# A one-core adaLN + mixture-of-experts kernel: prologue split piece by piece, expert layer in two halves

## The chip, the cores and the metric

One core of one Trainium2 chip runs the whole program. The metric is device time in microseconds (us) of one execution, the median of several. TensorE is PE (PEld its weight loads), VectorE is DVE, ScalarE is ACT, GpSimd is POOL, SyncE is SP, which in this kernel only issues DMAs and waits.

## The reference, cut to what matters

```python
# layer 0, 8 sequences of 1024 steps, 512 features
gate = sigmoid(h @ Wh.T + z_t @ Wz.T + b);  h = tanh(h * (1 - alpha) + gate * z_t)   # scan, h starts as cond
x = x + int8_linear(hs)                       # 512 x 512, one scale for all of hs
# layer 1
d = rsqrt(einsum('bi,io->bo', ys * ys, w * w) + eps);  y = einsum(x * ys, w) * d
probs = softmax(rmsnorm(y) @ router_w.T + router_b)      # 8 experts, each takes its top 1024 of 8192 tokens
ye = gelu(xe @ fc1.T + b1) @ fc2.T + b2                  # 512 -> 2048 -> 512 for each expert
x = x + scatter_add(ye * gates) / gate_sums
```

## The kernel before, in words

Float32 products are made of half-precision ones: each matrix is scaled by a power of two, its high part is rounded to fp16 (`*_hi`, done by ACT or DVE) and the rest is its low part (`*_lo`); a product is hi*hi + hi*lo + lo*hi. The kernel has five stages, and the engines are coupled by semaphores alone. Each engine executes its own program in the order in which it is written.

**Prologue.** SP issues loads of `wh`, `wz` (1 MB each), the gate bias, the first state `h0` and `alpha`; then seven auxiliary loads (`mod_w`, its transpose, the router and others), then the first two blocks of x. DVE waits for the five loads (L1213), takes the largest absolute weight, and hands it to POOL (`partition_all_reduce`, L1617), since one power-of-two scale holds over all partitions. DVE scales the gate bias and splits it into three bf16 parts (L1228 to L1231), scales both weights whole (L1233, L1234), rounds them (L1235, L1236) and makes the low parts (L1237, L1238). PE first computes the sums for `d` twice: 16 fp32 products in one layout (L700) and four in another (L705). Once the split is complete it does the 84 products of the first block of x and the bias (`x_products`, L560, L564), 16 fp32 products for the routing table (L717) and 16 fp32 products of `wh` and `h0` (L725). POOL splits the first two blocks of x into bf16 parts (`pool_split`, L1596 to L1602).

**Scan.** 1024 steps in 128 blocks of 8. A step is 48 products of `wh` with the state (L522), a sigmoid on ACT (L814), a multiply-add scan on DVE (L1078), a tanh on ACT (L820, L824), and the new low part on DVE. Behind the 48 products PE does 10 or 11 x-products of the next block. SP loads x two blocks ahead (`load_block`); each load waits for three counters of earlier blocks. Small jobs for later stages (`dve_tops`, `act_mod_hi`) sit at chosen steps of blocks 0 to 5.

**Dense layer and routing.** After it, 30 rounds of bisection find each expert's threshold (L1412 to L1426); DVE uses their waits to take maxima of the first expert's weights (`EARLY_MAX`, from round 10). Then DVE computes the scales (`w_scale(0, 0)`, L1187 and L1381 to L1389), builds the first expert's token list (L1490 to L1495, products L641), and POOL gathers the tokens' rows by indirect DMA.

**Experts.** For each of 8 experts, PE transposes eight chunks of 128 gathered rows (`pe_xe_t`, L633); ACT and DVE turn each chunk to a high and a low part (L971, L1397). First layer: 32 groups of 12 products (L667). Group j covers row block f = j // 2 and token half j % 2. ACT applies gelu (L982), DVE makes the high and low parts of `mid` (L1523, L1526). Before the second layer (L685, eight chunks of 48 products) PE waits for all 32 groups of `mid`:

```python
nc.tensor.wait_ge(mid_ready, (e + 1) * (2 * F))
nc.tensor.wait_ge(w_lo_ready, (2 * e + 2) * F)
```

For the first expert, all eight chunks are transposed ahead of the first layer, in two banks in turn, and the second expert's list is built in the same stretch: PE runs list product n just ahead of group 2n + 2, and DVE makes its operands just behind group 2n.

## Time and profile before

| | us |
|---|---|
| median of 3 runs (3646.74 to 3648.18) | 3647.01 |
| the profiled execution: its own time | 3650.16 |
| the profiled execution: span from first to last instruction | 3648.3 |
| prologue, until the first product of the scan | 48 |
| scan, until the last block's products | about 1780 |
| dense layer and routing, until the first expert's first product | about 400 |
| eight experts, until the end | about 1420 |

PE is busy 3428.2 us of the span (94%), DVE 2322.4 (64%), ACT 1671.5 (46%), POOL 225.3 (6%). The useful reading is the chain of waits: it follows the last instruction back, at each step to what released it. A row of it is a start time, a duration and the instruction or wait that filled this time. The table gives the stages by the start times of that chain.

### The profile page before, as it was taken

What the parts mean: (1) busy time and instruction counts of PE and PEld (TensorE: products, weight loads), DVE (VectorE), ACT (ScalarE), POOL (GpSimd) and SP (SyncE); (2) the same over time, 40 slices, a digit from 0 to 9 for tenths busy, and PEclk for the clock granted to TensorE, in tenths of its full rate; (3) what the DMA queues carried; (4) which work ended last, traced back from release to release, by engine and by line L of the source; (5) the groups of instructions that cost most, each with busy time, mean ns of one, the idle gap of its engine ahead of it and who ended that gap; (6) DMA issues with size and microseconds to landing.
All of it is one profiled execution on the core that took longest, in us unless ns stands there. A gap on an engine that the chain in (4) does not pass through costs nothing.

```text
span 3648.3 us, 170133 instructions
## 1 busy us (share of the span) xinstructions
PE 3428.2 (94%) x69009; PEld 2424.8 (66%) x69009; DVE 2322.4 (64%) x9218; ACT 1671.5 (46%) x7881; POOL 225.3 (6%) x183
## 2 busy tenths in 40 slices
PE   7999999999999999999999935999999999999999
PEld 6899999999999999999845522444444444444444
DVE  6666666666666666666566677666666666666561
ACT  2555555555555555555567723323323333323230
POOL 1000000000000000000000000111111111010101
PEclk9999999999999999999999967999999999999999
DMA  2000000000000000000035422232222222222211
GB/s 83 11 9 10 9 10 10 9 10 9 10 9 9 10 9 10 9 10 10 17 130 180 173 105 73 73 81 67 75 69 72 72 70 72 69 75 67 76 55 24
DMA packets 118171, 177.86 MB, mean 49 GB/s; under 512 B 75305, under 2 KB 75305, under 8 KB 109234
## 3 DMA queue, kind: packets, MB, share of 16 engines
q1 hardware_dynamic: 99378, 126.25, 9.8%
q0 software_dynamic: 18688, 50.34, 6.5%
q8 instruction: 50, 0.82, 0.1%
q14 instruction: 55, 0.45, 0.0%
HBM read 126.20 MB, written 50.35 MB: 48 GB/s over the span
## 4 chain that ended last, share of the span: by engine, by line
PE 85%; ACT 5%; DVE 5%; issue 3%; DMA 2%; DVEq 0%; ACTq 0%; POOLq 0%; SPq 0%; POOL 0%
PE bank L522 39%; PE bank L685 18%; PE bank L667 18%; PE bank L564 5%; PE bank L609 3%; ACT arena L814 3%; ACT arena L820 1%; DMA arena<-x_feat_dram 1%; PE bank L633 1%; PE bank L582 1%; DVE arena L1412 1%; DVE arena L1492 0%; PE bank L622 0%; PE bank L641 0%; ACT arena L982 0%
## 5 line engine op out<-in xcount | busy, mean ns | idle before, releaser
L522 PE MATMUL bank<-arena 128*128 128x32 f16 x49152 | 1405.2, 177 | 52.7 <-ACT arena L820 3.1
L522 PEld LDWEIGHTS bank<-arena 128*128 128x128 f16 x49152 | 1302.8, 96 | 173.0 <-ACT arena L820 123.1
L1078 DVE TENSOR_TENSOR_SCAN bank<-arena 128x32 f32<-128x32 f32 x2048 | 477.4, 233 | 522.7 <-ACT arena L814 511.2
L685 PE MATMUL bank<-arena 128*128 128x512 f16 x3072 | 677.9, 380 | 2.2 <-DVE arena L1526 2.2
L667 PE MATMUL bank<-arena 128*128 128x512 f16 x3072 | 670.6, 380 | 4.1 <-issue 4.1
L814 ACT ACTIVATE arena<-bank 128x16 f32<-128x16 f32 x2048 | 382.5, 187 | 634.9 <-PE bank L522 634.3
L667 PEld LDWEIGHTS bank<-arena 128*128 128x128 f16 x3072 | 298.4, 97 | 369.3 <-issue 10.8
L685 PEld LDWEIGHTS bank<-arena 128*128 128x128 f16 x3072 | 296.0, 97 | 359.2 <-issue 5.2
L564 PE MATMUL bank<-arena 128*128 128x64 bf16 x10240 | 464.8, 192 | 0.2 <-issue 0.2
L1086 DVE TENSOR_TENSOR arena<-arena 128x16 f16<-128x16 f32 x2048 | 360.8, 176 | 137.6 <-ACT arena L824 0.5
L820 ACT ACTIVATE arena<-bank 128x16 f16<-128x16 f32 x2048 | 378.9, 185 | 141.0 <-DVE bank L1078 0.6
L982 ACT ACTIVATE arena<-bank,arena 128x512 f32<-128x512 f32 x256 | 199.3, 778 | 471.2 <-PE bank L667 427.3
L824 ACT ACTIVATE arena<-bank 128x16 f32<-128x16 f32 x2048 | 369.3, 180 | 0.0
L564 PEld LDWEIGHTS bank<-arena 128*128 128x128 f16 x10240 | 366.2, 97 | 0.3 <-issue 0.3
L1088 DVE TENSOR_TENSOR arena<-arena 128x16 f32<-128x16 f32 x2048 | 346.9, 169 | 0.0
L1556 DVE SCALAR_TENSOR_TENSOR arena<-bank,arena 128x512 f32<-128x512 f32 x64 | 48.1, 752 | 314.6 <-PE bank L685 314.6
L971 ACT ACTIVATE arena<-bank,arena 128x128 f16<-128x128 f32 x256 | 72.7, 367 | 360.2 <-PE bank L633 360.0
L965 ACT ACTIVATE arena<-arena 128x512 f16<-128x512 f32 x256 | 165.8, 717 | 98.9 <-DVEq L1390 98.9
L609 PE MATMUL bank<-arena 128*128 128x512 f16 (+1 forms) x1536 | 201.0, 285 | 6.9 <-DVE arena L1151 5.7
L1523 DVE TENSOR_SCALAR arena<-arena 128x512 f16<-128x512 f32 x256 | 124.6, 487 | 125.1 <-ACT arena L982 123.2
L1526 DVE SCALAR_TENSOR_TENSOR arena<-arena 128x512 f16<-128x512 f32 x256 | 192.6, 752 | 9.1
L1406 DVE SCALAR_TENSOR_TENSOR arena<-arena 128x512 f16<-128x512 f32 x256 | 177.4, 747 | 5.9 <-ACT arena L965 5.9
(204 smaller groups left out, 2277.5 us busy)
## 6 DMA issues: line engine op xcount, KB each, us to landing
arena<-fc_t_dram SPq DMA_DIRECT2D x64, 1024.0 KB, 9.2
arena<-x_scan_dram SPq DMA_DIRECT2D x128, 128.0 KB, 2.2
arena<-x_feat_dram POOLq DMA_DIRECT2D x16, 1024.0 KB, 6.7
out_dram<-arena SPq DMA_DIRECT2D x64, 256.0 KB, 2.1
xn_rows<-arena SPq DMA_DIRECT2D x64, 256.0 KB, 2.1
arena<-d_dram SPq DMA_DIRECT2D x1, 2048.0 KB, 8.5
arena<-fc_b_dram SPq DMA_DIRECT2D x8, 256.0 KB, 9.7
arena<-wh_t_dram SPq DMA_DIRECT2D x1, 1024.0 KB
```

The lines of the kernel that those rows point to most:

```text
L522: ins = nc.tensor.matmul(step_sums(par, m, s), w[:, k, m * P:(m + 1) * P], step_states(h, k), start=False, stop=False, skip_group_check=True)
L564: nc.tensor.matmul(sums(par, m, 0, SB * B), w[:, k, cols], xparts[par][:, part, k, :], start=False, stop=False, skip_group_check=True)
L609: ins = nc.tensor.matmul(dst, x_operand(b, half, s, hx, k), weights[:, hw, k, :], start=(k == 0 and (hx, hw) == PARTS[0]), stop=(k == K - ...
L667: ins = nc.tensor.matmul(banks[4 + j % 4][:, :], fc1_hl[:, a, f, k, :], xe_t[:, b, k, half * 512:(half + 1) * 512], start=(k == 0 and (a, ...
L685: ins = nc.tensor.matmul(banks[2 + c % 2][:, :], mid[:, a, f, c * P:(c + 1) * P], fc2_hl[:, b, f, :], start=(f == 0 and (a, b) == (0, 0)), ...
L814: nc.scalar.activation(gate[:, j * HC:(j + 1) * HC, 1].rearrange("p (k b) -> p k b", b=B), pre(par, j, s), ACT.Sigmoid, scale=unscale).the ...
L820: nc.scalar.activation(h_hi_flat[:, j * HC:(j + 1) * HC], v, ACT.Tanh).then_inc(hi_ready, 1)
L824: nc.scalar.activation(hring_flat[par][:, s, j * HC:(j + 1) * HC], v, ACT.Tanh).then_inc(h_ready, 1)
L982: nc.scalar.activation(mid_f32[j % 4], banks[4 + j % 4][:, :], ACT.Gelu, bias=fc1_bias[par][:, j // 2:j // 2 + 1], scale=scales[:, 4:5]).t ...
L1078: v.tensor_tensor_scan(step_v(j).rearrange("p c w -> p (c w)"), gate[:, c, :].rearrange("p c w -> p (c w)"), zl[par][:, s, c, :].rearrange ...
L1086: v.tensor_tensor(h_lo_flat[:, c], hr, h_hi_flat[:, c], ALU.subtract).then_inc(lo_ready, 1)
L1088: v.tensor_tensor(nxt, hr, leak[:, c], ALU.mult).then_inc(lh_ready, 1)
```

## The change

- **Weights** come first, in four loads of half a matrix. The gate bias, `h0`, `alpha` and the first two blocks of x are issued from ACT's queue. The buffers of the prologue move to another part of the region of states, and `mod_t` and what the routing table needs move to rows that the scan writes last.
- **Maxima** are taken for each of the four parts as it lands. POOL runs one `partition_all_reduce` on a zero at its very start, and the real one where it was. The split of the first two blocks moves from POOL to ACT and DVE.
- **Split.** The weights are no longer scaled in place. ACT rounds scale * w to fp16 in eight pieces, and DVE makes the low part of each piece in one operation. The bias is split unscaled and multiplied by a row that holds the scale instead of ones; `h0` is scaled by itself.
- **PE's prologue** is the 4 bias products, the 16 fp32 products of `wh` and the scaled `h0`, and the other 80 x-products once the pieces are there.
- **Moved into the scan:** the sums for `d` (block 0, two products a step), the square root (ACT, block 1), the reciprocal, the routing table's 16 fp32 products (block 2, two a step), the copy of the table and the index tables (DVE, blocks 1 to 3). The second layout of `d` goes; `d_dram` is written instead by four DMAs of single fp32 elements, between `load_block(5)` and `load_block(6)` on SP.
- **Routing:** maxima from round 5, the scale's steps two a round from round 24.
- **First expert:** four of eight chunks ahead of the first layer, in four banks; the others ahead of groups 4 to 7. List product n stands ahead of group 5 + 2n.
- **Halves:** group j is row block j % 16 and token half j // 16. The second layer waits for the first 16 groups, and at its fifth chunk for all 32.

The diff, cut to its core (semaphores, region layout and repeated forms left out):

```diff
-            for dst, src in ((wh, wh_t), (wz, wz_t), (gb_row[0:1, :], gate_bias), (h0, cond_t),
-                             (alpha_sb, alpha)):
-                sp.dma_start(dst, src).then_inc(loaded, 16)
+            for n, (dst, src) in enumerate(W_PARTS):
+                sp.dma_start(dst, src).then_inc(w_in[n], 16)
...
+            for n in range(2, 6):
+                load_block(n, n % 2)
             sp.wait_ge(d_row_ready, 1)
-            sp.dma_start(d_dram, d_flat[0:B, 0:H]).then_inc(d_row_stored, 16)
-            sp.wait_ge(d_row_stored, 16)
+                for k in range(K):
+                    sp.dma_start(d_dram.rearrange("b (k p) -> k p b", k=K)[k], d_t[:, k]).then_inc(d_row_stored, 16)
+            sp.wait_ge(d_row_stored, 16 * K)
...
-        def pe_block(n, par, more=True):
+        def pe_d_sums(which):
+            for i in which:
+                m, k = i // K, i % K
+                ins = nc.tensor.matmul(banks[6][:, m * B:(m + 1) * B], mod_sq[:, k, m * P:(m + 1) * P], ysq[:, k, :],
+                                       start=(i == 0), stop=(i == K * K - 1), skip_group_check=True)
...
+        def pe_block(n, par, more=True, d_sums=False, route=False):
...
+                    pe_d_sums(range(2 * s, 2 * s + 2))
...
+                    pe_route(range(2 * s, 2 * s + 2))
...
-            for f in range(F):
-                if first:
+            for j in range(2 * F):
+                half, f = j // F, j % F
+                if first and half == 0:
                     nc.tensor.wait_ge(w_lo_ready, f + 1)
+                if first and j in LATE_XE_AT:
+                    pe_xe_t(0, LATE_XE_AT[j])
+                if first and j in SECOND_LIST_AT:
+                    pe_list(1, SECOND_LIST_AT[j], in_fc2, LIST_BANK[1])
...
-            nc.tensor.wait_ge(mid_ready, (e + 1) * (2 * F))
+            nc.tensor.wait_ge(mid_ready, e * (2 * F) + F)
             nc.tensor.wait_ge(w_lo_ready, (2 * e + 2) * F)
             for c in range(CT):
+                if c == CT // 2:
+                    nc.tensor.wait_ge(mid_ready, (e + 1) * (2 * F))
...
+        SECOND_LIST_AT = {5 + 2 * n: n for n in range(LN)}
+        LATE_XE_AT = {4 + n: CT // 2 + n for n in range(CT // 2)}
...
             pe.wait_ge(parts_in, 16 * 3)
-            x_products(0, range(X_PRODUCTS))
+            pe.wait_ge(w_scaled, 1)
+            x_products(0, range(0, X_PRODUCTS, X_EACH))
             for m in range(K):
                 for k in range(K):
                     nc.tensor.matmul(sums(0, m, 0, B), wh[:, k, m * P:(m + 1) * P],
-                                     h0[:, k, :], start=False, stop=False, skip_group_check=True)
+                                     h0_scaled[:, k, :], start=False, stop=False, skip_group_check=True)
+            pe.wait_ge(xparts_ready, 1)
+            pe.wait_ge(split_ready, K)
+            x_products(0, [i for i in range(X_PRODUCTS) if i % X_EACH])
+            pe.wait_ge(split_ready, 2 * K)
+            pe_block(0, 0, d_sums=True)
+            pe_block(1, 1)
+            pe_block(2, 0, route=True)
...
+        EARLY_MAX = {5 + f: f for f in range(F)}
+        EARLY_RED, EARLY_SCALE = 5 + F, 24
...
-            act_block(1, 1, unscale)
+            act_block(1, 1, unscale, d_root_at=1)
...
+            for n, (raw_part, hi_part, lo_part) in enumerate(((wz, wz_hi, wz_lo), (wh, wh_hi, wh_lo))):
+                for k in range(K):
+                    v.wait_ge(w_part_hi, n * K + k + 1)
+                    v.scalar_tensor_tensor(lo_part[:, k], raw_part[:, k], small[:, 0:1], hi_part[:, k],
+                                           ALU.mult, ALU.subtract).then_inc(split_ready, 1)
...
+            pchain(g.memset(small[:, 62:63], 0.0))
+            pchain(g.partition_all_reduce(small[:, 63:64], small[:, 62:63], P, ABSMAX))
             pchain(g.memset(ident, 0.0))
```

## Rows read from the trace of the kernel before

**Rows 1.** The page: the chain that ended last, by engine.
```profile
PE 85%; ACT 5%; DVE 5%; issue 3%; DMA 2%; DVEq 0%; ACTq 0%; POOLq 0%; SPq 0%; POOL 0%
```

**Rows 2.** The chain of waits, 0 to 80 us: start, us, what.
```profile
9.18 2.29 DVE arena L1213
...
13.86 4.64 issue
...
36.38 1.07 PE bank L564 x20
...
40.23 3.60 PE bank L717 x32
43.83 4.43 PE bank L725 x32
48.26 1.29 PE bank L522 x48
```

**Rows 3.** POOL's timeline, 0 to 20 us: start, us, instruction, idle before it.
```profile
11.40 0.28 POOL L1608 TENSOR_SCALAR_AFFINE_SELECT arena<-arena 128x128 f32<-128x128 f32 x1 [10.34 <-issue]
...
18.50 0.41 POOL L1617 PARTITION_ALL_REDUCE arena<-arena  x1 [5.83 <-issue]
```

**Rows 4.** Instructions of line 1625, POOL's next all-reduce, which ran at 71.0.
```profile
L1625 POOLq MODIFY_POOL_CONFIG  x2: 11/11/11, 37.1 to 37.1; - x2
```

**Rows 5.** The timeline of all engines, 0 to 48 us.
```profile
6.90 4.06 SPq L450 DMA_DIRECT2D arena<-x_scan_dram  x2
...
18.10 7.00 PE L700 MATMUL bank<-arena 128*128 128x8 f32 x32 [18.10 <-DVEq L1221]
...
20.36 0.41 DVE L1230 CAST arena<-arena 1x512 bf16<-1x512 f32 x1
...
23.14 0.68 DVE L1231 TENSOR_TENSOR arena<-arena 1x512 f32<-1x512 f32 x1
```

**Rows 6.** The page's DMA issues: count, KB each, us to landing.
```profile
arena<-d_dram SPq DMA_DIRECT2D x1, 2048.0 KB, 8.5
```

**Rows 7.** What L522, the scan's products, sat idle for: us, times.
```profile
  ACT arena L820: 126.1, 705
```

**Rows 8.** ACT's timeline where softmax's exponential follows a copy.
```profile
2126.54 1.28 ACT L953 ACT_TABLE_LOAD   x1
2127.83 0.63 ACT L953 ACTIVATE arena<-arena 128x512 f32<-128x512 f32 x1
```

**Rows 9.** The chain of waits, start of the first expert.
```profile
2213.19 1.13 PE bank L633 x4
2214.34 1.15 ACT arena L971 x4
...
2226.72 4.67 PE bank L667 x12
...
2288.18 41.46 PE bank L667 x192
```

**Rows 10.** PE's timeline behind the first expert's first layer.
```profile
2331.81 0.66 PE L633 MATMUL bank<-arena 128*128 128x128 f32 x4 [2.18 <-DVE arena L1526]
```

**Rows 11.** Waits of PE, 2340 us to the end: us, times, longest.
```profile
PE bank L633 <- DVE arena L1526: 14.5, 6, 2.5
...
PE bank L685 <- DVE arena L1526: 2.2, 1, 2.2
```

**Rows 12.** The chain of waits, second and third expert, between the layers.
```profile
2507.25 1.11 PE bank L633 x4
2508.36 11.58 PE bank L685 x48
2519.94 0.44 PE bank L633 x4
...
2683.31 10.39 PE bank L685 x48
```

**Rows 13.** DVE's timeline, last low parts of fc2 weights, second expert.
```profile
2502.08 1.41 DVE L1406 SCALAR_TENSOR_TENSOR arena<-arena 128x512 f16<-128x512 f32 x2
```

More of the change, by code:

```diff
@@ L224, in adaln_ffn_kernel @@
         xn_rows = nc.dram_tensor("xn_rows", [T, H], f32, kind="Internal").ap()
-        loaded = sem("loaded")
+        w_in = [sem(f"w_in{n}") for n in range(4)]
+        bias_in = sem("bias_in")
+        state_in = sem("state_in")
+        w_scaled = sem("w_scaled")
+        w_part_hi = sem("w_part_hi")
         dve_step = sem("dve_step")
@@ L672, in pe_expert @@
-            nc.tensor.wait_ge(mid_ready, (e + 1) * (2 * F))
+                if first and j in LATE_XE_AT:
+                    pe_xe_t(0, LATE_XE_AT[j])
+                if first and j in SECOND_LIST_AT:
+                    pe_list(1, SECOND_LIST_AT[j], in_fc2, LIST_BANK[1])
+                if f == 0:
+                    nc.tensor.wait_ge(xtr_moved, e * CT + (half + 1) * (CT // 2))
+                if not (first and j < 4):
+                    nc.tensor.wait_ge(mid_f32_ready, e * (2 * F) + j - 3)
@@ new lines, in pe_expert @@
+                if j == 3 and more:
+                    nc.tensor.wait_ge(got_ready, 1 if first else e + 2)
+                for k in range(K):
+                    for a, b in PARTS:
+                        ins = nc.tensor.matmul(banks[4 + j % 4][:, :], fc1_hl[:, a, f, k, :],
+                                               xe_t[:, b, k, half * 512:(half + 1) * 512],
+                                               start=(k == 0 and (a, b) == (0, 0)),
+                                               stop=(k == K - 1 and (a, b) == (1, 0)))
@@ L768, in _ @@
                 pe_list(0, n, in_mid_f32, LIST_BANK[0])
-            for c in range(CT):
+            for c in range(CT // 2):
                 pe_xe_t(0, c)
@@ L1005, in _ @@
                 w_hi(0, f, 0)
-            for c in range(CT):
+            for c in range(CT // 2):
                 move_xe(0, c)
@@ L1025, in dve_part, with dve_d, dve_tables @@
                 v.tensor_tensor(xparts[par][:, 2], xres, xparts[par][:, 1], ALU.subtract).then_inc(xparts_ready, 1)
+        def dve_d(slot):
+            v = nc.vector
+            if slot == 0:
+                v.wait_ge(aux_root, 1)
+                v.reciprocal(d_t, d_t).then_inc(d_row_ready, 1)
+            elif slot == 1:
+                v.wait_ge(d_row_ready, 1)
+                for k in range(K):
+                    ins = v.tensor_tensor(g_t[:, k], bc(d_t[:, k, :, None], [P, B, E]),
+                                          bc(rnw[:, k, None, :], [P, B, E]), ALU.mult)
+                ins.then_inc(aux_ready, 1)
+            else:
+                v.wait_ge(aux_done, 2)
+                v.tensor_copy(route_sb.rearrange("p k n -> p (k n)"), banks[7][:, 0:K * B * E]).then_inc(route_in, 1)
+        def dve_tables(slot):
+            v = nc.vector
+            if slot == 0:
+                v.wait_ge(iota_ready, 4)
+                v.tensor_copy(iota_p, iota_i)
+                v.tensor_copy(iota_c, iota_i[:, 0:CT])
+                v.tensor_copy(tile_b, tile_i)
+                v.tensor_copy(row_b, row_i)
+            else:
+                chain(v.tensor_scalar(near_i, apart_i, E - 1, None, ALU.bitwise_and))
+                v.tensor_scalar(same_e, near_i, 0.0, None, ALU.is_equal)
+                chain(v.tensor_scalar(later, apart_i, float(P), None, ALU.is_gt))
+                chain(v.tensor_tensor(before_e, same_e, later, ALU.mult))
         def dve_tops(slot):
@@ L1390, in w_scale @@
                 v.sem_inc(scale_ready, 1)
+            def w_scale(e, layer):
+                for _ in w_scale_parts(e, layer):
+                    pass
             def xe_lo(e, c):
@@ L1578, in _ @@
                 w_lo(0, 0, f)
-                if f >= F - CT:
-                    xe_lo(0, f - (F - CT))
+                if f == FIRST_XE_AT:
+                    for c in range(CT // 2):
+                        xe_lo(0, c)
             dve_expert(0, 0)
```

319 lines of the change are left out of this document (152 added, 167 removed).

## The prediction, made before the changed kernel was run

> **What bounds the kernel now.** I read the page first. PE is on the chain that ended last for 85% of the span [rows 1], so three things can pay: time before PE's long stages start, time in which PE waits inside them, and products taken away. I then followed the chain of waits stage by stage and looked only where its rows are not PE.
>
> In the prologue nearly nothing is PE until 36 us. DVE's first maximum starts at 9.18, when the loads are there; then the chain stands 4.64 us in "issue" until POOL's all-reduce at 18.50 [rows 2, 3]; then DVE's bias split and six whole-matrix operations; then PE's 12 us of products until the scan starts at 48.26 [rows 2]. The reader should see that POOL's two long idle times, 10.34 and 5.83 us, have nothing that released them: the instruction was there and did not start [rows 3].
>
> In the scan PE waits for the tanh 126.1 us over 1024 steps, 0.12 us a step [rows 7]. A step is 1.74 us (about 1780 us for 1024), PE is full, and what is added to a step lengthens it. In the expert stage the first expert's first 16 groups are slow: its first layer starts at 2226.72, and the 16 groups that run back to back start only at 2288.18 [rows 9]. And each expert has a hole of 2.2 to 2.4 us between its layers, where PE waits for the last low part of `mid` [rows 10, 11].
>
> **The change, part by part.** The sum is made against the profiled execution, 3650.16 us, which lies 3.15 above the median of 3647.01.
>
> *Start of the scan.* The new path is: largest weight, all-reduce, scale, then PE. I first time POOL, because its program now has an all-reduce ahead of the affine select. The all-reduce was late by 5.83 us behind the iotas and the affine select by 10.34 us behind a memset [rows 3]. The next all-reduce, after other kinds of instruction, has again a pool configuration ahead of it [rows 4], so I read the idle times as a load of code at each change of kind, and the new order has three changes instead of two before the scale. From 1.1 us: 5.8 + 0.4 for the all-reduce on a zero, 10.3 for the affine select, 1.3 for it and the iotas, 5.8 + 0.4 for the real one: 25.1 us, against 18.9 before. Bounds: if a load once made stays, the last 5.8 is gone (19.3); if each change costs the 10.34 of the dearer row, it is 34.
>
> From the all-reduce's end to the first bias cast before were 1.4 us (18.91 to 20.36) [rows 3, 5]; four scale steps and two short operations take that again: scale ready at 26.5. Then PE: the 4 bias products, 0.2; 32 passes of `wh` and `h0`, which have the shape of L700 from an idle PE and so cost its 7.0 [rows 5], not the 4.43 of L725 [rows 2]; 80 x-products at 1.07 for 20, 4.3 [rows 2]. Under these 11.5 us lie ACT's eight pieces and DVE's eight at about 0.7 each [rows 13], done after some 6.5, and DVE's square of `mod_w` (2.3, as the whole-matrix maximum of rows 2), the block maxima and the int8 cast, done after about 12; the first step wants DVE at 12.7. The scan starts at 38.0 instead of 48.26: **-10.3**.
>
> GPSIMD Engine Reference, section 2.1, in the Trainium skill says that the first call of a freshly loaded POOL kernel costs about 6 us more, counted from the configuration. The 5.83 of the all-reduce agrees and the 10.34 does not; by it the sum for POOL would be 21.2 instead of 25.1, and the time 3.9 lower.
>
> *Moved into the scan.* The sums for `d` and the routing table are 32 passes each. L717 ran 32 in 3.60 [rows 2]; 0.12 us a step hides 1.0 of it over 8 steps [rows 7], 2.6 is left, twice: **+5.2**. If they fall wholly into a shadow it is 0; at the pace of L725 and with nothing hidden it is 8.9. I take the middle because PE hardly waits there.
>
> The square root in block 1 changes ACT's table twice: 1.28 each [rows 8] and 0.3 for itself, of which a gap of about 0.3 in ACT's step hides the last: **+2.5** on the loop of states, where before it lay in the prologue. Nothing lower than 0 and nothing higher than the full 2.9 by rows. ScalarE: Activation LUTs, "What ACT_TABLE_LOAD costs", in the Trainium skill puts a change of table at about 2.66 us, its drain included; the row shows the exponential 1.29 us after the load began [rows 8]. By the page this term would be 5.3 and the time 2.8 later.
>
> DVE's tables, reciprocal and copies are 2.6 us of short operations at nine places; most steps absorb an operation of 0.4, the long ones do not: **+0.6** (0 to 2.6).
>
> SP's four DMAs of single elements: the load of a block of x has 512 pieces and takes SP 2.03 to issue (4.06 for two) [rows 5]. These have 1024 pieces each, so 4.1 each, 16.2 for four. They stand behind `load_block(5)`, which can issue at block 2 (16 steps, 27.7 us into the scan, +2.0). Behind them come the broadcast of 2 MB (8.5 to land) [rows 6] and `load_block(6)`, whose x DVE wants at block 4, step 1, 33 steps or 57.1 us in. 29.7 + 16.2 + 2 for the last landing + 0.4 for an issue + 8.5 + 1.5 for x behind it (2, 0.4 and 1.5 are estimates from SP's issues beside [rows 5, 6]) is 58.3: **+1.0**. Bounds 0 and about 15 (pieces that cost twice as much).
>
> The prologue and the scan together: -10.3 + 5.2 + 2.5 + 0.6 + 1.0 = **-1.0**.
>
> *Routing.* The ten scale operations that stood between the slots and the list go into waits of rounds that already hide most of a 0.6 us maximum: -1.6 + 0.5 = **-1.1**.
>
> *First expert.* The first layer now wants four chunks. The first is transposed at 2213.19; the gathers follow 1.3 us apart, so the fourth is 3.9 later, and 1.13 + 1.15 + 1.15 [rows 9] puts its low part at 2220.5 instead of 2226.7: **-6.2**. The first 16 groups took 61.46 us (2226.72 to 2288.18). The same 16 at the later pace, 41.46 / 16 = 2.59, are 41.5; the first is 2.1 longer (4.67); four transposes, 0.66 at most each [rows 10], and eight list products of 0.36 come to 5.5. That makes 49.1: **-12.4**. What filled the difference was a chain from gelu over the list's operands back to PE, two groups long; with list product n at group 5 + 2n it has four groups. DVE's work in that stretch is by my count 48 us (16 pairs of 1.25 for `mid`, eight lists of 1.7, 14 maxima of 0.6, four low parts of 1.15, the list's start), so it is nearly full; if that shows, up to the whole 12.4 is lost.
>
> *Halves.* The holes are 2.2 (first), 14.5 (six) and 2.2 (last): 18.9 [rows 10, 11]. Behind a hole PE is slower for a while: in the second expert the transposes took 1.11 against 0.44 and the first chunk 11.58 against 10.39 [rows 12], 1.9 in all. Three of the eight experts show this (12.07, 11.58, 11.39 for that chunk), the others 0.2: 6.3 in all. The wait is then for a group that ended 40 us earlier, so both go: **-25.2**. The next wait on that line is for the low parts of fc2; in the second expert their last operation ended at 2503.49 [rows 13], 1.35 before PE's last group ended at 2504.84. So it just clears. If it did not clear by 1 us, 8 us would stay.
>
> *Sum.* -1.0 - 1.1 - 6.2 - 12.4 - 25.2 = -45.9, or 3604.3 for a profiled execution and **3601** for the median.
>
> **The rivals.** *POOL is not late* (25%). If the first load of code serves the second all-reduce, or costs less, DVE decides: bias split 3.5 (20.36 to 23.82, [rows 5]) from about 3.5 us, state 1.4, the split of block 0 until 9.8, four maxima of half 2.29, a split of block 1, ready at 15.9; scale at 17.3, scan at 28.8. With a load that stays it is 32.2. The time is **3592 to 3595**. For it: an idle time with no releaser says nothing of what is loaded. Against: the configuration at 37.1 [rows 4].
>
> *DVE fills the first expert* (10%). The first 16 groups keep the old pace and 12.4 is not gained: **3613**. For it: 48 us of work in 49. Against: the four buffers of `mid_f32` allow several groups of lag.
>
> *The holes stay* (5%), because the fc2 weights are the later wait: some 8 to 19 of the 25 stay, **3609 to 3620**. Rows 13 speak against it by 1.35 us.
>
> *Slower* (3%). The single-element DMAs starve the scan: `load_block(6)` and all later ones stand behind them on SP. To lose 45.9 us they would have to hold SP some 47 longer than the 16.2, about 63 us or 15 ns a piece where x showed 4. At twice that, 30 ns, the time is **3660**. For it: nothing in this trace writes single elements. Against: 4 ns a piece in the nearest row.
>
> **How the numbers follow.** My forecast has 50%, its own range 3595 to 3608 (the 5.2 between 0 and 8.9, SP's 1.0 and DVE's 0.6 up to some 3 more). The rivals have 25, 10, 5 and 3%, and 7% is for what I have not seen. The range 3588 to 3614 leaves out about 1 in 10 on either side. A measurement of this kernel can tell about 0.2% (7 us) from no change. All cases but the last lie far below that, so: faster 96%, within 0.2% 1%, slower 3%.
>
> **What would show it.** The start of the first L522 products near 38; POOL's real all-reduce near 25 with an idle time of "issue" ahead of it, or near 15 if the rival is right; two table loads in block 1; x_scan waits on DVE in block 4; the first layer of the first expert at 6 us less distance from its first transpose, and its first 16 groups in 49 us; no PE wait on L1526, and no chunk of 11 us or more. The prediction fails if POOL or SP holds the scan, or if PE's hole comes back under another name.

## The result, and the profile after

The changed kernel takes **3616.14 us** (median of 4 runs, 3614.12 to 3617.90) against 3646.88 for the kernel before (4 runs on the same chip, 3644.85 to 3648.18). The ratio is 0.9913, with a 95% interval of 0.9900 to 0.9925. So it is faster by 30.7 us. I had predicted 45.9 us less and a range of 3588 to 3614, so the sign is right, and the time lies 15 us above the forecast and 2 above the range. The profiled execution took 3616.36, its span 3614.7.

The prologue answers to [rows 2, 3, 5]. The chain of waits, 0 to 38 us (start, us, what):

```profile
2.33 12.16 DMA arena<-x_scan_dram
...
14.59 1.28 ACT L837
...
17.75 4.52 DVE arena L1327 x4
...
24.69 0.16 DVE arena L1338
...
25.36 6.79 PE bank L754 x32
32.14 4.28 PE bank L605 x80
36.42 1.21 PE bank L555 x48
```

L1327 are the four weight maxima, L1338 is the last operation of the scale, L754 `wh` with the scaled `h0`, L605 the x-products, and L555 the scan's products (L522 before). The scan starts at 36.42 instead of 48.26. At the front of the chain stands a transfer: block 0 of x, issued at 2.33, lands at 14.49, and DVE, in its order, takes its share of that block ahead of the maxima. POOL's timeline over the same stretch:

```profile
1.10 0.40 POOL L1687 PARTITION_ALL_REDUCE arena<-arena  x1
...
1.92 0.29 POOL L1689 TENSOR_SCALAR_AFFINE_SELECT arena<-arena 128x128 f32<-128x128 f32 x1 [0.16 <-POOL arena L1688]
...
14.50 0.23 POOL L1693 IOTA arena<- 128x128 int32 x1 [11.75 <-issue]
...
22.59 0.49 POOL L1698 PARTITION_ALL_REDUCE arena<-arena  x1 [7.42 <-DVE arena L1329]
```

The all-reduce on a zero and the select ran at once. The first iota was the one to stand, 11.75 us with no releaser, and the real all-reduce started right behind DVE's maximum.

In the scan, blocks 0 and 1 are about as long as I had said, and block 2 is not. A step's length is taken here from its second sigmoid on ACT to that of the next step. The chain of waits in block 2:

```profile
74.78 1.09 PE bank L555 x44
75.88 0.57 issue
...
77.05 0.22 issue
77.27 1.47 PE bank L555 x2
...
78.95 7.04 another core or an unknown queue
...
86.32 1.47 PE bank L555 x48
87.79 0.93 PE bank L544 x4
```

PE stands inside one group of 48 products, and then ACT stands 7.04 us ahead of a second sigmoid, the one that ends step 2. The step takes 11.97 us instead of 2.00. The windows of that stretch (length, busy us and count of each engine, PEclk, DMA share, GB/s):

```profile
72.00:76.00 4.00, 3.88 (x121) 3.77 (x121) 2.50 (x14) 1.78 (x12) 0.00 (x0) 1.00 1.20 35
76.00:80.00 4.00, 2.15 (x19) 1.80 (x19) 0.23 (x1) 0.19 (x1) 0.00 (x0) 0.68 1.51 5
80.00:84.00 4.00, 0.00 (x0) 0.00 (x0) 0.00 (x0) 0.00 (x0) 0.00 (x0) 0.50 1.68 0
84.00:88.00 4.00, 1.68 (x50) 1.68 (x51) 1.19 (x10) 1.26 (x10) 0.00 (x0) 0.50 0.50 1
88.00:92.00 4.00, 4.00 (x81) 4.00 (x81) 1.92 (x12) 1.75 (x12) 0.00 (x0) 0.50 0.08 12
```

Between 80 and 84 us no engine executes anything, the DMA queues are busy beyond full share (1.68), and they move 0 GB/s. That is what a great many tiny pieces look like: full time, no bytes. They are the four stores of `d`, in SP's timeline:

```profile
71.72 2.38 SPq L473 DMA_DIRECT2D d_dram<-arena  x4
91.00 0.36 SPq L475 DMA_DIRECT2D arena<-d_dram  x1
```

SP waits for them until 91.0. The elements hold up instructions on their way too. DMA queue 8 of the profile carries instructions; its packets, MB and share of 16 engines at 60 to 70 us, and then at 76 to 85:

```profile
q8 instruction: 2, 0.03, 1.2%
q8 instruction: 1, 0.02, 6.0%
```

That is 0.96 us for each of the first two packets (1.2% of 16 engines over 10 us, halved) and 8.6 us for the third. The granted clock of PE fell to 0.50 (1.2 GHz) while PE stood, and stands at that level in the window 88 to 92 too, so that steps 4 to 7 take 2.6 to 2.9 us each.

The first expert answers to [rows 9, 10]. The chain of waits from its first transpose (L679), with the first layer (L714) and the second (L734); then PE's timeline between the layers; then DVE's:

```profile
2221.45 1.13 PE bank L679 x4
2222.60 1.15 ACT arena L1024 x4
2223.78 2.17 DVE arena L1482 x8
2226.09 13.07 PE bank L714 x48
...
2320.46 1.08 PE bank L679 x4
2321.55 11.38 PE bank L734 x48
```

```profile
2311.69 3.62 PE L714 MATMUL bank<-arena 128*128 128x512 f16 x16
2320.46 1.08 PE L679 MATMUL bank<-arena 128*128 128x128 f32 x4 [5.16 <-issue]
```

```profile
2297.80 0.15 DVE L1279 TENSOR_SCALAR arena<-arena 128x1 int32<-128x1 int32 x1 [5.94 <-POOL arena L1745]
```

The last of the four early chunks is transposed at 2221.45, the first at 2218.53. The first layer starts 7.56 us behind that first transpose (13.5 before), and the first 16 groups take 46.95 us (61.46 before). But ahead of the second layer there is a hole of 5.16 us, with slow transposes (1.08) and a slow first chunk (11.38) behind it, where the hole was 2.18. DVE's row tells why: it stood 5.94 us for POOL's all-reduce of the fc2 weights.

### The profile page after: what moved, and what is told of

Its sections match the earlier page's. It is cut to its first block, busy times and chain, and to the rows that moved or that the text cites. A ratio compares the mean times of both kernels' runs of the same rounds, so it can differ in the third digit from the quotient of the medians.

```text
span 3614.7 us, 169998 instructions
## 1 busy us (share of the span) xinstructions
PE 3412.0 (94%) x68985; PEld 2424.4 (67%) x69001; DVE 2311.2 (64%) x9222; ACT 1679.4 (46%) x7895; POOL 215.0 (6%) x176
## 4 chain that ended last, share of the span: by engine, by line
PE 86%; ACT 5%; DVE 4%; issue 3%; DMA 2%; another core or an unknown queue 0%; ACTq 0%; POOL 0%; DVEq 0%; POOLq 0%
PE bank L555 39%; PE bank L734 18%; PE bank L714 18%; PE bank L605 5%; PE bank L650 3%; ACT arena L858 3%; ACT arena L864 1%; DMA arena<-x_feat_dram 1%; PE bank L679 1%; PE bank L623 1%; DVE arena L1497 1%; PE bank L663 0%; DMA arena<-x_scan_dram 0%; PE bank L687 0%; DVE arena L1228 0%
## 5 line engine op out<-in xcount | busy, mean ns | idle before, releaser
L555 PE MATMUL bank<-arena 128*128 128x32 f16 x49152 | 1405.8, 177 | 66.0 <-ACT arena L864 13.2
L555 PEld LDWEIGHTS bank<-arena 128*128 128x128 f16 x49152 | 1303.3, 96 | 184.9 <-ACT arena L864 131.8
L714 PE MATMUL bank<-arena 128*128 128x512 f16 x3072 | 670.1, 380 | 6.4 <-issue 3.7
L734 PE MATMUL bank<-arena 128*128 128x512 f16 x3072 | 675.0, 379 | 0.0
L714 PEld LDWEIGHTS bank<-arena 128*128 128x128 f16 x3072 | 297.9, 97 | 370.9 <-issue 11.9
L734 PEld LDWEIGHTS bank<-arena 128*128 128x128 f16 x3072 | 295.2, 97 | 354.5 <-issue 1.4
L605 PE MATMUL bank<-arena 128*128 128x64 bf16 x10240 | 466.5, 192 | 0.0
L605 PEld LDWEIGHTS bank<-arena 128*128 128x128 f16 x10240 | 368.9, 97 | 0.0
```

Of the source, the lines that this page charges most:

```text
L555: ins = nc.tensor.matmul(step_sums(par, m, s), w[:, k, m * P:(m + 1) * P], step_states(h, k), start=False, stop=False, skip_group_check=True)
L605: nc.tensor.matmul(sums(par, m, 0, SB * B), w[:, k, cols], xparts[par][:, part, k, :], start=False, stop=False, skip_group_check=True)
L714: ins = nc.tensor.matmul(banks[4 + j % 4][:, :], fc1_hl[:, a, f, k, :], xe_t[:, b, k, half * 512:(half + 1) * 512], start=(k == 0 and (a, ...
L734: ins = nc.tensor.matmul(banks[2 + c % 2][:, :], mid[:, a, f, c * P:(c + 1) * P], fc2_hl[:, b, f, :], start=(f == 0 and (a, b) == (0, 0)), ...
```

## The experiments

The times were taken in four sets, the last three on different chips, each with its own runs of the kernel before (medians 3646.88 for the change, then 3648.38, 3648.78 and 3649.03). So each kernel is compared with those of its own set; the change is worth -30.7 us by that measure. The four runs of one kernel lie up to 4.7 us apart, and the 95% interval of a ratio reaches 5 to 6 us to either side. So a difference of a few us between two kernels is not shown by their medians; where I build on one, it is read from the traces, by the length of a block or by the start of the scan.

### Store of d in rows

```diff
-                for k in range(K):
-                    sp.dma_start(d_dram.rearrange("b (k p) -> k p b", k=K)[k], d_t[:, k]).then_inc(d_row_stored, 16)
+            sp.dma_start(d_dram.rearrange("b o -> (b o)").rearrange("(p n) -> p n", p=P), d_t.rearrange("p k b -> p (k b)")).then_inc(d_row_stored, 16)
...
```

> The changed kernel with its four DMAs of 4096 single elements to d_dram replaced by one DMA of 128 rows of 128 bytes. The order of d in memory is then another one, so the output is not the reference's; the amount of work is the same. Theory (the single elements fill the 16 DMA queues from 74 to 91 us, and the next piece of ACT's program, itself fetched by DMA, waits behind them): the step of block 2 that took 11.97 us takes about 2.0, the three steps at 2.6 to 2.9 us behind it take 2.0, and the time falls by 12 to 13 us, to about 3603. Rival (the stall comes from the code that the change unrolled, whatever the DMAs do): the long step stays, 3616.

Measured: 3607.31 (3604.49 to 3608.77), ratio 0.9886 [0.9870, 0.9903], that is -41.1 against before, 10.3 better than the change. Step 2 of block 2 takes 1.98 us. That is short of the 12 to 13 us that I had expected: two long steps stay in block 2 (3.22 and 2.77), and one at block 3, step 7 (4.35). The long step itself is gone with the elements, so the rival, unrolled code whatever the DMAs do, is out.

### Store of d, later

```diff
-            for n in range(2, 6):
+            for n in range(2, 16):
                 load_block(n, n % 2)
...
-            with sp.Fori(3, NBLK // 2) as i:
+            with sp.Fori(8, NBLK // 2) as i:
```

> The changed kernel with the same four single-element DMAs and the broadcast behind them moved on SP from behind load_block(5) to behind load_block(15), when PE, ACT and DVE run their loops. Nothing is left out. Theory (what the elements hold up is the fetch of program code): in the loop no code is fetched, so no step is long although the DMA queues are as full, about 3603. Rival 1 (the elements hold up the loads of x, or SP does): the stall moves with them to about block 13, 3613 to 3616. Rival 2 (unrolled code alone): the long step in block 2 stays, 3616.

Measured: 3618.21 (3615.00 to 3618.47), ratio 0.9916 [0.9900, 0.9933], -30.2 against before. The theory fell. Block 2 is clean of the stall, but it stands in block 12, where the store now goes out (SP, 215.53): steps 2 to 5 take 5.92, 7.33, 2.75 and 3.83 us, and the block 13.4 more than its neighbours' 13.87. The windows of this kernel, with the same columns:

```profile
220.00:224.00 4.00, 0.41 (x15) 0.42 (x16) 0.65 (x4) 0.77 (x7) 0.00 (x0) 0.82 1.37 1
224.00:228.00 4.00, 1.26 (x35) 1.00 (x32) 0.26 (x2) 0.35 (x2) 0.00 (x0) 0.50 1.72 0
```

ACT waited 11.0 us there in three waits for something outside the core's engines. There PE, ACT and DVE are well inside their loops, where block 2's code was written out. So the stall belongs to the store and not to the place. Instructions that are fetched for the first time are not needed for it: from 218 to 232 us the trace has no packet of instructions at all, and PE stands 4.2 us inside a group of 48 products all the same. The loads of x that the first rival names are not it either, since no engine waits for one there.

This run shows one thing more. With store and broadcast away, block 2 has no long step and takes 15.9 us, and the broadcast of `d`, now from 236.44 to 244.05, leaves no hole in PE's loop.

### POOL's maximum ahead of the gathers

```diff
             def pool_expert(e, par, more=True):
+                if isinstance(e, int) and e == 0:
+                    layer_max(1)
                 if more:
                     for c in range(4):
                         gather(e + 1, 1 - par, c)
-                layer_max(2 * e + 1)
+                if not (isinstance(e, int) and e == 0):
+                    layer_max(2 * e + 1)
```

For the first expert, the maximum now stands in front of the gathers of the second expert's tokens.

> The changed kernel, but for the first expert POOL does the all-reduce of the fc2 maximum ahead of the four gathers for the second expert instead of behind them. Theory (the list's later end, group 21 instead of 17, delays the gathers, the all-reduce queued behind them, DVE's scale, the fc2 splits, and so PE's second layer by 5.2 us with 1.6 of slower products behind): DVE's wait of 5.9 us for the all-reduce and PE's hole of 5.2 us go, time 3609 to 3610. Rival (DVE is simply full in the first expert, so the splits are late anyhow): the hole stays within 1 us, 3616.

Measured: 3610.40 (3608.12 to 3612.86), ratio 0.9897 [0.9881, 0.9914], -38.0 against before, 7.2 better than the change. POOL's and PE's timelines of this kernel:

```profile
2285.85 0.60 POOL L1745 PARTITION_ALL_REDUCE arena<-arena  x1 [59.77 <-DVEq L1441]
2293.59 0.96 POOL L1727 DMA_INDIRECT arena<-xn_rows,arena  x1 [7.14 <-DVE arena L1600]
```

```profile
2315.75 0.60 PE L679 MATMUL bank<-arena 128*128 128x128 f32 x4
2316.18 10.55 PE L734 MATMUL bank<-arena 128*128 128x512 f16 x48
```

The all-reduce runs 11.6 us earlier, at 2285.85 instead of 2297.44, and hole, slow transposes and slow chunk are gone together. From the first layer's start to the second layer's it is 5.9 us shorter than in the change, and the first chunk is 1.0 shorter.

### The kernel before, with the halves alone

```diff
-            for f in range(F):
-                for half in range(2):
-                    j = 2 * f + half
+            for j in range(2 * F):
+                half, f = j // F, j % F
...
-            nc.tensor.wait_ge(mid_ready, (e + 1) * (2 * F))
+            nc.tensor.wait_ge(mid_ready, e * (2 * F) + F)
             for c in range(CT):
+                if c == CT // 2:
+                    nc.tensor.wait_ge(mid_ready, (e + 1) * (2 * F))
```

> The kernel before with the expert layer in halves and nothing else of the change (order of the 32 groups, their bias and columns, the two waits). Theory (the holes of 18.9 us and the 6.3 us of slower products behind them go, no other wait takes their place): 3647 minus 25.2, 3622. Rival (the low parts of fc2 are the later wait in some experts): 3628 to 3640, with PE waits of 1 to 2 us before the second layer.

Measured: 3625.15 (3624.79 to 3626.57), ratio 0.9939 [0.9922, 0.9956], -23.2 against before; the span is 25.4 shorter (3622.9), and 25.1 of that lies behind the start of the first expert's first layer, with no wait of PE on L1526 left. The median is 3 us above the expected 3622, inside the noise. The term of 25.2 stands by the trace, alone and without the rest of the change.

### Both repairs, with a store that is right

```diff
+                        nc.tensor.transpose(banks[6][0:K * B, P:2 * P], d_t.rearrange("p k b -> p (k b)"),
+                                            ident).then_inc(d_turned, 1)
...
+                v.wait_ge(d_turned, 1)
+                v.tensor_copy(d_flat[0:K * B, 0:P], banks[6][0:K * B, P:2 * P]).then_inc(d_turned_moved, 1)
...
+                sp.dma_start(d_dram[:, k * P:(k + 1) * P], d_flat[k * B:(k + 1) * B, 0:P]).then_inc(d_row_stored, 16)
```

> After, with POOL's maximum put ahead of the first expert's gathers as in the run before, and d turned by one PE transpose (block 2, step 0) and one DVE copy (step 1), so that it is stored by four DMAs of rows of 512 bytes instead of 4096 single elements. Theory (the cost of the store hangs on the number of its elements, and the two repairs add up): the store's repair was worth 8.8 us, POOL's order 5.7, together 3601.6; expected 3600 to 3603, block 2 without a step over 2.5 us, no idle time of PE for an all-reduce in the first expert, the transpose and copy under 0.5 us. Rival (the stall comes from any store and read-back of d in the scan's loop-free part): 3609 to 3612, a long step stays in block 2.

Measured: 3598.88 (3596.89 to 3600.37), ratio 0.9861 [0.9845, 0.9878], -49.9 against before and 19.2 better than the change. The two repairs add up (10.3 + 7.2 = 17.5). Block 2 is 18.7 us long (28.8 in the change), but the expectation of no step over 2.5 us failed: step 5 takes 3.94. The median is 1 us below the expected range. The chain there:

```profile
80.90 1.02 PE bank L556 x41
81.92 1.79 issue
83.71 0.33 PE bank L556 x7
```

This is PE again without an instruction inside a group, while the 2 MB broadcast of `d` goes on (a DMA share of 0.79 at 76 to 80 us).

### The prologue, in five runs

From here on each kernel holds the two repairs, but for the change with the auxiliary loads held back, in this part, and the last run of all. DVE's order, with ACT's in the same way:

```diff
-            dve_part(0, 0, 1)
-            dve_part(0, 0, 2)
...
             v.wait_ge(w_part_hi, n * K + k + 1)
...
+            dve_part(0, 0, 1)
+            dve_part(0, 0, 2)
```

> The kernel before this one in the list, and in the prologue DVE takes the weights' maxima and makes the scale ahead of its share of the split of the x blocks, and ACT rounds the weights' pieces ahead of its share. Theory (the start of the scan is set by block 0 of x, which lands at 14.5 us and for which DVE stands in order ahead of the maxima): the maxima run as the quarters land, the last from about 14 us, the all-reduce at about 15.5 to 17, the scale at about 18, the scan starts at 29 to 32 instead of 37; time 3594 to 3597. Rival (POOL, idle until 14.5 by itself, and its chain behind it decide): the all-reduce cannot start before about 19, scan at 34 to 35, 3599 to 3600. Second rival (PE's x-products, which need the x parts, become last): scan at 36 to 37, no gain, 3601 to 3603.

Measured: 3599.01 (3596.05 to 3600.14), ratio 0.9863 [0.9846, 0.9879], -49.8 against before: nothing beyond -49.9, as the rival with POOL had it. DVE's maximum was ready at 14.95, 7.3 us earlier, but the scan started only 0.7 us earlier (35.68 instead of 36.37). POOL's timeline took the rest back:

```profile
15.43 0.23 POOL L1700 IOTA arena<- 128x128 int32 x1 [12.62 <-issue]
...
22.09 0.41 POOL L1705 PARTITION_ALL_REDUCE arena<-arena  x1 [6.00 <-issue]
```

Then the same kernel with the auxiliary loads held back and the three bias rows sent ahead of them, and the change itself with only the hold:

```diff
+            for par in range(2):
+                sp.wait_ge(xblk_in[par], 16)
             for dst, src in ((mod_sb, mod_w),
```

> The kernel before this one in the list, and SP sends the three bias rows first and then holds its seven auxiliary loads until both first blocks of x have landed. Theory (x lands late because 512 short pieces share the queues with all the other loads): x lands 2 to 4 us earlier, and POOL's idle time ends earlier with it; with the weights first the start of the scan moves by less than 2 us, 3592 to 3597; the d sums in block 0 may wait for mod_w, which now lands later, at most 3 us. Rival (the landing is set by the x blocks' own descriptors on ACT's queue): the landing stays within 1 us of where it was.

> After, with one edit: SP holds its seven auxiliary loads until both first blocks of x have landed. Theory (block 0 of x lands at 14.5 us because it shares the queues with 4 MB and more of other loads, and DVE waits for it ahead of the maxima): it lands 2 to 4 us earlier, the scan starts 2 to 4 us earlier, 3612 to 3614; POOL's iota, idle until 14.50 with nothing that released it, runs earlier too. Rival (x lands late by its own 512 short pieces; POOL's idle time is a fixed cost): landing, iota and scan stay within 1 us, 3615 to 3617.

Measured: 3599.52 (3599.44 to 3599.61), ratio 0.9865 [0.9848, 0.9881], -49.3; and 3619.12 (3618.39 to 3620.45), ratio 0.9919 [0.9902, 0.9935], -29.7. The landing theory held: with the loads held back, ACT has block 0 of x at 10.63 instead of 14.59. The gain from it did not come. In the second of the two the maxima are ready at 18.50, 3.8 us earlier, and the chain of waits then reads:

```profile
18.34 0.17 DVE arena L1331
18.50 4.24 issue
22.74 0.42 POOL arena L1700
```

The scan starts 1.2 us earlier, which the run does not show in its time: its blocks 0 to 7, with the single elements in block 2, are 1.5 us longer than the change's. POOL's iota came 1.1 us earlier only (13.38), and its idle time ahead of the all-reduce was 8.70. So there are two bounds on the change's prologue that lie on each other at 22.3 to 22.7 us: DVE behind x, and POOL's second idle time. I then took POOL's away:

```diff
-            g.iota(iota_i, pattern=[[1, P]], base=0, channel_multiplier=0).then_inc(iota_ready, 1)
...
             g.partition_all_reduce(small[:, 8:9], small[:, 7:8], P, ABSMAX).then_inc(wmax_out, 1)
+            g.iota(iota_i, pattern=[[1, P]], base=0, channel_multiplier=0).then_inc(iota_ready, 1)
...
```

> The kernel with the weights' maxima ahead of the x blocks' split, and on POOL the four iotas moved behind the real all-reduce, so that no other kind of instruction than the select and the cast stands between the two all-reduces. There the maxima were ready at 14.79 and POOL still stood idle 6.00 us until 22.09. Theory (POOL's change from iota to all-reduce costs these 6 us, and the idle time ahead of the iota is the same thing): the all-reduce runs within 1 us of the maxima, the scale is there at about 16.5, the scan starts at 28 to 30 instead of 35.7, 3591 to 3594. Rival (POOL executes nothing until some 22 us, whatever its order): all-reduce at 21 to 23 again, scan at 35 to 36.5, 3598 to 3600. Second rival (the first custom instruction's code stays only if it is used at once; the all-reduce waits the 11 to 12 us that the iota waited): all-reduce at about 14.5 to 15.5, as by the theory, and the iotas idle 6 to 12 us behind it, where nothing waits for them.

> The turned-store kernel with only POOL's iotas moved behind the real all-reduce; DVE keeps its order (x blocks ahead of the weights' maxima, ready at 22.3). Theory (in the changed kernel two bounds lay on each other: POOL's idle time, over at about 22, and DVE behind x, ready at 22.29, so that neither alone gives anything): the all-reduce still runs at 22.5, scan at 36 to 36.5, 3598 to 3600. Rival (POOL was never a bound once DVE is late, and DVE's reorder alone should have gained but was lost elsewhere): the same here, but then the run with both reordered also stays at 35 to 36.

Measured: with DVE's reorder 3592.99 (3590.71 to 3593.54), ratio 0.9842 [0.9826, 0.9859], -56.0 against before; without it 3598.34 (3597.20 to 3600.69), ratio 0.9861 [0.9845, 0.9878], -50.7. The four cells are -49.9 (neither), -49.8 (DVE alone), -50.7 (POOL alone) and -56.0 (both); they come from two sets, and the start of the scan bears them out, 36.37, 35.68, 36.14 and 29.60. POOL's timeline of the kernel with both:

```profile
15.02 0.36 POOL L1701 PARTITION_ALL_REDUCE arena<-arena  x1 [12.27 <-DVE arena L1334]
22.02 0.23 POOL L1702 IOTA arena<- 128x128 int32 x1 [6.64 <-issue]
```

The all-reduce now starts as soon as DVE has the maximum, and the idle time of 6.64 us follows the iotas to their new place, where nothing waits. Theory and second rival of this run say the same up to here, and it does not part them: the maximum is ready at 14.9, so whether the all-reduce could have run at once or would have stood until 14.5 like the iotas stays open. The next bound on the start of the scan is in the chain of waits of the same kernel:

```profile
9.81 0.68 SPq L468
...
11.16 6.92 DMA arena<-arena
...
18.13 0.40 PE bank L605 x4
```

These are the three bias rows, issued behind the auxiliary loads. This is the fastest version of the study.

### PE's loop entered later

```diff
             pe_block(3, 1)
-            with nc.Fori(2, NBLK // 2 - 1, engines=PE_ONLY, hint_back_edge=True,
+            pe_block(4, 0)
+            pe_block(5, 1)
+            with nc.Fori(3, NBLK // 2 - 1, engines=PE_ONLY, hint_back_edge=True,
```

> The turned-store kernel with PE's blocks 4 and 5 written out ahead of its loop, which starts at block 6 instead of 4. Theory (the 4.44 us step at block 3, step 7 is PE's entry into its loop, 2.3 us without instructions): the long step is gone from block 3 and stands at block 5, step 7, time within 2 us of 3598.9. Rival (it is set by time or by other engines' jobs in block 3): it stays in block 3.

Measured: 3598.06 (3597.52 to 3600.99), ratio 0.9861 [0.9845, 0.9878], -51.0. The long step left block 3 and stands at block 5, step 7, with 3.10 us instead of 4.44, in PE's timeline:

```profile
130.53 1.40 PE L556 MATMUL bank<-arena 128*128 128x32 f16 x48 [1.37 <-ACT arena L870]
```

So it is the entry into the loop. Of the 1.37 us PE stands 0.98 behind the end of the tanh that it had waited for, by the chain of waits, where it stood 2.26 behind it at block 3. Why it costs less here is not tried.

### Half as many single elements

```diff
-                for k in range(K):
+                for k in range(2):
                     sp.dma_start(d_dram.rearrange("b (k p) -> k p b", k=K)[k], d_t[:, k]).then_inc(d_row_stored, 16)
-            sp.wait_ge(d_row_stored, 16 * K)
+            sp.dma_start(d_dram[:, 256:512], mod_sb[0:8, 0, 0:256]).then_inc(d_row_stored, 16)
+            sp.wait_ge(d_row_stored, 16 * 3)
```

> After, with half of d stored by two DMAs of single elements (2048 in place of 4096), and in place of the other half one DMA of 8 rows of 1024 bytes of the modulation weights (that half of d is left out, so later values differ). Theory (PE and ACT stand while the engines work off single elements, so the stall goes by their number): the stall of block 2, step 2 (10.2 us beyond a step) shrinks to 4 to 6 us, 3609 to 3612. Rival (any such store stalls by a fixed amount): the step stays at 10 to 12 us and the time at 3615 to 3617. Second rival (up to some number the queues take them without a stall): no long step, 3606 to 3608.

Measured: 3615.25 (3614.55 to 3616.13), ratio 0.9906 [0.9890, 0.9923], -33.8, 3.0 better than the change. Block 2 takes 25.9 us, with 2.9 off its 28.8. Against the 18.7 of the kernel with no single element the stall costs 10.1 us for 4096 and 7.2 for 2048. So it is neither fixed nor in proportion: half the elements took away 3 of 10 us. The expectation of 4 to 6 us failed on the high side. The median lies where the rival with a fixed stall had it, but step 2 does not: it takes 8.90 us instead of 11.97.

## Why the prediction was wrong

The ledger is made from the profiled executions, with the first instruction of each stage as its mark. What a block of the scan costs is counted above a block of the settled loop (13.87).

| step | predicted | measured |
|---|---|---|
| start of the scan | -10.3 | -11.8 |
| sums for `d`, block 0 | +2.6 | +1.8 |
| routing table, block 2 | +2.6 | +2.0 |
| square root's table loads | +2.5 | +2.6 |
| SP's single elements | +1.0 | +10.1 |
| PE without instructions: broadcast, loop entry | none | +5.5 |
| scale operations moved into the routing | -1.1 | -1.0 |
| first expert, start of the first layer | -6.2 | -6.0 |
| first expert, first 16 groups | -12.4 | -14.5 |
| first expert, new hole | none | +7.2 (medians) |
| halves | -25.2 | -25.4 (alone, by the span) |

**SP's single-element DMAs** is the step that failed. The term was +1.0, with bounds of 0 and about 15, and it measured 10.1; the run with a store in rows gave back 10.3. I had sized it for the wrong victim. That 10.1 lies inside the bounds is luck: they were made for a late load of x. I counted what SP takes to issue 1024 pieces (4.1 us each) and asked whether `load_block(6)` would be late. SP issued all four in 2.38 us, no load of x was waited for, and my rival *slower*, which rests on the same starvation, did not occur. What happened: while the queues worked off the elements (16.9 us until SP's wait was over), PE, ACT and DVE stood without a wait that the trace can name. By what path the elements stop them stays open. The row to ask for was not the issue time of x's 512 pieces but the time in which the queues finish pieces of four bytes, and who else uses them. That nothing in the trace of before writes single elements was a reason for a wide term, not for a small chance.

**The first expert's new hole** is the other failed step: not in my sum at all. I had timed list product n at groups 5 + 2n against PE and DVE, and left out that the list ends four groups later, that POOL's gathers stand behind it, and that the all-reduce of the fc2 weights stands behind the gathers in POOL's order. Its scale, the fc2 splits and PE's second layer follow from it. Had I written down what is queued behind a waiting instruction on each engine, the hole would have been in the sum. The maximum ahead of the gathers gave back 7.2 us by the medians, 6.9 by the trace. In my count, 2.2 + 1.9 of this hole were gains booked under halves, so the hole was moved in the change and made longer, and not removed.

**PE without instructions** was not foreseen either. In block 2, step 5 of the turned-store kernel PE stands for 1.8 us during the broadcast (1.0 to 1.8 in four of the kernels with rows or turned rows, at whichever step the broadcast fell), and 2.3 us at the loop's entry. The 5.5 is what blocks 2 and 3 are too long in that kernel, 2.8 and 2.7, with the slow clock behind each. That the entry is the cause of the second was shown by the run with the later loop. The first goes with store and broadcast: with both moved to block 12, block 2 is 15.9 us long and has no hole. Moved there, the broadcast makes none in the loop, so code that is written out seems to be needed as well. Which of the two makes the hole, and how, is not shown.

**The start of the scan** came out within 1.5 us, but partly by luck. I had 25.1 us for the end of the real all-reduce by three idle times of POOL. There were two, 11.75 and then (where DVE did not hide it) 6.0 to 8.7, as in [rows 3], and the all-reduce on a zero cost none. So "the new order has three changes" is wrong, and the bound is near 22.1 to 22.7. That POOL is late all the same, and my rival *POOL is not late* wrong, was shown by the DVE reorder, which alone gave 0.1 us, and by the four cells. DVE was not ready at 15.9, as that rival had it, but at 22.3: block 0 of x landed at 14.5 us, beside SP's loads, 12.2 us behind its issue, where I had it in hand by 9.8. GPSIMD Engine Reference, section 2.1, in the Trainium skill has about 6 us for a fresh kernel's first call: the 6.00 and the 6.64 agree, the 7.03 to 8.70 of three other runs and the 11.75 and the 12.62 do not.

**The table loads** cost 2.6 us together with the root (1.28 each, 0.29 for the root). ACT's timeline in block 1:

```profile
56.18 1.28 ACT L850 ACT_TABLE_LOAD   x1
57.47 0.29 ACT L850 ACTIVATE arena<-bank,arena 128x32 f32<-128x32 f32 x1
57.78 1.28 ACT L858 ACT_TABLE_LOAD   x1
```

ScalarE: Activation LUTs, "What ACT_TABLE_LOAD costs", in the Trainium skill gives 2.66 us a change, about half of it a drain. The load's 1.28 agrees; a drain does not show, since ACT is idle for 0.02 us at most on either side of each load. So 5.3 for two would have been too much here.

**DVE fills the first expert** did not happen: the first 16 groups gained 2.1 us more than predicted. **The holes stay** did not happen in seven experts: PE has no wait ahead of their second layers, and the halves alone bring what was booked. Each kernel has one trace, and its runs lie up to 4.7 us apart, so single terms of 1 us in the table are no finer than that.

**DVE's tables** (+0.6) have no line in the table, since no run sets them apart. From the first product of the scan to that of block 8 it is 21.5 us longer than before, and the scan's lines in the table add up to 22.0.

**Slips of the working.** The path over SP adds up to 58.3 against 57.1, which is 1.2 and not 1.0. The rival *slower*, at 30 ns a piece, would by its own numbers hold SP 60 us beyond the 63 that it needs, so 3707 and not 3660. And PE does not wait 126.1 us for the tanh: [rows 7] count the idle time of the weight loads too. The page has 123.1 us of it there, and PE itself, idle 52.7 us ahead of L522 in all, waited 3.1 of them for the tanh. The two terms made from it, +2.6 each, came out at +1.8 and +2.0, so more of the passes was hidden than this idle time could hide.

The failed terms add up: 9.1 us for the store, 5.5 for PE without instructions and 7.2 for the hole make 21.8. The other terms of the table came out 4.8 better together, the dense stage 3.3 beyond its term, and 1.6 is in none of them (0.6 of it what I had put down for DVE's tables). The dense stage is no accident of this execution: from the scan's last product to the first expert's first transpose, all twelve kernels with the change are 2.5 to 4.5 us shorter than before, and the kernel before with the halves alone is 0.6 shorter. Only 1.0 of that, the scale's steps, has a cause shown. That leaves 12.1, which is what lies between my 3604.3 for a profiled execution and the 3616.4 of this one. The median is 3 us further off, since the profiled execution of before lay 3.15 above its median and that of the changed kernel only 0.2.

## What to carry to other kernels

Price a DMA by its number of pieces where these are tiny, and look for who else needs the queues: 4096 elements of four bytes, 16 KB in all, cost a loop of 1.7 us steps 10 to 13 us, and one transpose with one copy ahead of the store takes that away. Where an operation moves later, follow it through the in-order queue of every engine that it passes (list, gather, all-reduce, scale, split), since a removed hole comes back at the first engine that has something else behind it. And where a repair gives nothing, look for a second bound at the same time before dropping it: here two single edits moved the start of the scan by 0.7 and 0.2 us, and both together by 6.8.

## What the runs showed of the hardware that was not expected

- Stores of single fp32 elements stop the engines: with 4096 of them a DMA share of 1.2 to 1.7 at 0 to 35 GB/s, no instruction on PE, DVE or ACT between 80 and 84 us. In loops the engines stand too, with 0.4 us of PE's work in 4 us. By what they are stopped stays open. PE's rows say "issue" and ACT's name something outside the core's engines. A packet of instructions took 8.6 us instead of 0.96 beside them, but in the loop there was none to wait for; late semaphore signals are not ruled out.
- POOL stands 5.8 to 8.7 us between an iota and an all-reduce, in either order, and 10.8 to 12.6 us ahead of the first iota while the loads go on. With an all-reduce as its first instruction the select and the cast behind it ran at 1.92 and 2.28, where the select stood 10.34 before [rows 3].
- PE's granted clock was 0.50 in the three windows from its halt at 79 us to 92, and each shorter hole (1.8, 2.3 us) had a window of 0.50 to 0.69 behind it.
- The two 128 KB loads of x, in pieces of 256 bytes, took 12.9 us to land (their median) beside 4.5 MB of other loads, and 8.1 with the auxiliary ones held back.
